# GroupNorm and windowed attention on eight cores: which engine takes which pieces of the statistics

**Trace summary.** The page is one execution under the profiler, slowest core; times in us unless marked ns, Lnnn a source line. Parts: engine busy times, 40 slices in busy tenths (PEclk is TensorE's granted clock), DMA queues, the critical chain, the costliest instruction groups (busy, mean ns, idle before and its releaser), DMA issues.

```text
span 125.8 us, 3944 instructions; the slowest of 8 cores (122.4 to 125.8 us)
## 1 busy us (share of the span) xinstructions
PE 108.3 (86%) x1673; PEld 101.0 (80%) x1673; DVE 73.2 (58%) x162; ACT 58.9 (47%) x110; POOL 62.0 (49%) x68
## 2 busy tenths in 40 slices
PE   0012959999999999999999999999999999995990
PEld 0011518899989999999999999999999998994990
DVE  1086497487108910598095919931995899794222
ACT  4064799399553953377546556623601421401000
POOL 7869940500005950189089916940694497640000
PEclk9999999599999999999999999999999999999689
DMA  3999999930000000000000000000001300045013
GB/s 63 246 268 289 319 319 318 328 135 5 0 3 16 5 0 0 5 0 5 0 5 5 3 0 5 0 5 0 5 0 62 136 0 8 0 158 223 0 68 136
DMA packets 3377, 9.88 MB, mean 79 GB/s; under 512 B 512, under 2 KB 1312, under 8 KB 3360
## 3 DMA queue, kind: packets, MB, share of 16 engines
q1 hardware_dynamic: 3360, 9.64, 24.0%
HBM read 7.18 MB, written 2.41 MB: 76 GB/s over the span
## 4 chain that ended last, share of the span: by engine, by line
PE 80%; DMA 10%; issue 3%; SPq 3%; ACT 1%; DVE 1%
PE acc L369 31%; PE acc L364 17%; PE acc L366 17%; DMA x_all<-in_x 10%; PE s_bank L383 6%; PE o_bank L402 5%; SPq L303 3%; PE acc L411 2%; PE o_bank L330 2%; ACT k_pair L512 1%; DVE x_all L583 1%
## 5 line engine op out<-in xcount | busy, mean ns | idle before, releaser
L713 POOL TENSOR_TENSOR probs<-probs,peak 128x384 f32<-128x384 f32 (+1 forms) x13 | 10.8, 833 | 35.2 <-DVE peak L553 35.2
L551 DVE TENSOR_TENSOR probs<-s_bank,mask 128x384 f32<-128x384 f32 (+1 forms) x13 | 7.2, 551 | 23.1 <-PE s_bank L383 23.1
L720 POOL TENSOR_TENSOR p_pair<-probs,inv_pair 128x768 f32<-128x768 f32 (+1 forms) x13 | 19.3, 1483 | 2.2 <-DVE inv_pair L562 0.9
L369 PE MATMUL acc<-x_hi,w_lo 128*128 128x384 f32 (+2 forms) x72 | 16.9, 343 | 0.0
L369 PE MATMUL acc<-x_hi,w_hi 128*128 128x384 f32 (+2 forms) x72 | 16.9, 343 | 0.0
L369 PE MATMUL acc<-x_lo,w_hi 128*128 128x384 f32 (+2 forms) x72 | 16.8, 341 | 0.0
L476 ACT ACTIVATE k_pair<-acc,k_bias,parity 128x384 f32<-128x384 f32 (+1 forms) x24 | 14.8, 672 | 3.9 <-PE acc L369 3.7
L726 POOL TENSOR_TENSOR x_all<-x_all,v_bias 128x384 f32<-128x384 f32 (+1 forms) x13 | 13.2, 1015 | 0.0
L369 PEld LDWEIGHTS acc<-x_lo,w_hi 128*128 128x128 f32 x72 | 13.1, 189 | 0.1
L369 PEld LDWEIGHTS acc<-x_hi,w_lo 128*128 128x128 f32 x72 | 13.1, 189 | 0.0
L369 PEld LDWEIGHTS acc<-x_hi,w_hi 128*128 128x128 f32 x72 | 13.1, 189 | 0.0
(11 more groups left out here) (79 smaller groups left out, 202.1 us busy)
## 6 DMA issues: line engine op xcount, KB each, us to landing
w_raw<-in_w SPq DMA_DIRECT2D x4, 576.0 KB, 15.2
x_all<-in_x SPq DMA_DIRECT2D x3, 576.0 KB, 7.1
out<-x_all SPq DMA_DIRECT2D x3, 576.0 KB, 3.5
x_all<-in_x SPq DMA_DIRECT2D x2, 512.0 KB, 11.5
x_all<-in_x SPq DMA_DIRECT2D x3, 256.0 KB, 12.5
x_all<-in_x SPq DMA_DIRECT2D x1, 624.0 KB, 10.3
out<-x_all SPq DMA_DIRECT2D x3, 208.0 KB, 1.9
x_all<-in_x SPq DMA_DIRECT2D x1, 240.0 KB, 12.6
```

Source lines behind the costliest of these rows:

```text
L369: mm = pe.matmul(dst, ws[wi][:, KINDS.index(kind), k, e * P:(e + 1) * P], xs[xi][:, k, last - n:last], **flags)
L713: pool.tensor_tensor(p, p, peak[0:n, t % 2, :].unsqueeze(2).to_broadcast([n, H, T]), ALU.subtract).then_inc(shifted, 1)
L720: pool.tensor_tensor(p_pair[t % 2][0:n], probs[t % 2][0:n].unsqueeze(2).to_broadcast([n, H, PAIR, T]), inv_pair[0:n, t % 2].unsqueeze(3).t ...
```

**Starting point.**

- time, median of 3 runs: 126.69 us (126.61 to 127.66)
- the profiled execution: time, span of its slowest core: 127.5 us, 125.8 us
- spans of cores 0 to 7, us: 125.8, 122.7, 122.4, 124.7, 124.1, 123.2, 123.0, 124.8
- PE, PEld busy share: 86%, 80%
- DVE, ACT, POOL busy share: 58%, 47%, 49%
- granted clock of TensorE, 21.5 to 23.0 us: 0.55 on core 0, 0.50 on core 6, 1.00 on the others
- granted clock of TensorE, 110 to 126 us: 0.89, 0.94, 0.99, 0.89, 0.88, 0.98, 0.95, 0.88 (cores 0 to 7)
- PE busy, 28 to 110 us: 82.0 of 82.0 us on every core

**Computes.**

```python
def _gn(v, G=32, eps=1e-05):                  # v: (B, T, N, C) = (4, 32, 98, 384), float32
    g = v.reshape(B_, H_, W_, G, C_ // G)
    m = jnp.mean(g, axis=(1, 2, 4), keepdims=True)
    s = jnp.var(g, axis=(1, 2, 4), keepdims=True)
    return ((g - m) / jnp.sqrt(s + eps)).reshape(v.shape)
...
qkv = (x @ w_qkv.T).reshape(B, T, N, 3, H, hd)   # H = 12, hd = 32
attn = softmax(causal(q @ k.T * hd ** -0.5))     # over the T = 32 positions, for each of the N
out = (attn @ v) @ w_proj.T + b_proj
...
x = x + attention(_gn(x))
```

**Modification.** VectorE takes mean and variance (`bn_stats`) of pieces 0, 1, 2, 3, 5 and 6 as one lot, and of 8 and 9 as a second lot. Each lot is aggregated by VectorE, and its moments are worked out by GpSimd instead of VectorE. ScalarE takes both sums of pieces 4 and 7; only pieces 10 and 11 are shared between VectorE and ScalarE. On TensorE the sums come in the order first lot, pieces 4 and 7, piece 10, second lot, piece 11, with idle matmuls between them; GpSimd no longer adds up the sums that ScalarE took alone.

```diff
@@ -54,15 +54,18 @@
 STATS_MAX = 512
 
 
-RANGED = (0, 1, 2, 3, 5)
-SCALAR_SUMMED = (4, 6)
-SUMMED = SCALAR_SUMMED + (7, 8, 9, 10, 11)
+
+LOTS = ((0, 1, 2, 3, 5, 6), (8, 9))
+RANGED = LOTS[0] + LOTS[1]
+SCALAR_SUMMED = (4, 7)
+SUMMED = SCALAR_SUMMED + (10, 11)
 assert sorted(RANGED + SUMMED) == list(range(PIECES))
 STATS = [-(-wide // STATS_MAX) if i in RANGED else 0 for i, wide in enumerate(PIECE_W)]
 STATS_AT = [sum(STATS[:i]) for i in range(PIECES + 1)]
 SCRAP = max(PIECE_W[i] for i in SUMMED)
 SUMS_WIDE = P
-RANGED_SHARE = sum(PIECE_W[i] for i in RANGED) / sum(PIECE_W)
+HALF_C = C // 2
+LOT_SHARES = [sum(PIECE_W[i] for i in lot) / sum(PIECE_W) for lot in LOTS]
 
 
...
         moments_ready = sem("moments_ready")
@@ -410,6 +412,16 @@
                 for _ in range(steps):
                     pe.matmul(acc[0][:, 0:wide], idle[:, 0:P], idle[:, 0:wide], start=True, stop=True)
 
+            def add_sums(n):
+
+                if n >= len(SCALAR_SUMMED):
+                    pe.wait_ge(vector_summed, n + 1 - len(SCALAR_SUMMED))
+                else:
+                    pe.wait_ge(scalar_summed, 2 * n + 1)
+                over_groups(group_ps[:, 0:1], off_share, sums[:, n, 0:1], start=False, stop=False)
+                pe.wait_ge(scalar_summed, n + 1 + min(n + 1, len(SCALAR_SUMMED)))
+                return over_groups(group_wide, sum_share, sums[:, n, :], start=False, stop=n == len(SUMMED) - 1)
+
 
             pe.wait_ge(member_ready, 3)
             pe.wait_ge(idle_cleared, 1)
@@ -419,23 +431,21 @@
             keep_awake(2)
             pe.wait_ge(raw_done, STATS_AT[4])
             keep_awake(2)
+            pe.wait_ge(shares_ready, 4)
+            pe.wait_ge(moments_ready, 1)
+            over_groups(group_first, lot_shares[0], moments[0][:, :], start=True, stop=False)
+            keep_awake(1)
+            add_sums(0)
+            add_sums(1)
+            keep_awake(1)
             pe.wait_ge(raw_done, STATS_AT[-1])
+            keep_awake(1, HALF_C)
+            add_sums(2)
+            pe.wait_ge(moments_ready, 2)
+            over_groups(group_first, lot_shares[1], moments[1][:, :], start=False, stop=False)
+            add_sums(3).then_inc(group_summed, 1)
             keep_awake(1)
-            pe.wait_ge(shares_ready, 3)
-            pe.wait_ge(moments_ready, 1)
-            over_groups(group_first, mean_share, moments[:, :], start=True, stop=False)
-            for n, i in enumerate(SUMMED):
-                if i not in SCALAR_SUMMED:
-                    pe.wait_ge(vector_summed, n + 1 - len(SCALAR_SUMMED))
-                    over_groups(group_ps[:, 0:1], off_share, sums[:, n, 0:1], start=False, stop=False)
-                    pe.wait_ge(scalar_summed, n + 1 + len(SCALAR_SUMMED))
-                    mm = over_groups(group_wide, sum_share, sums[:, n, :], start=False, stop=i == SUMMED[-1])
-                if n == len(SCALAR_SUMMED):
-                    pe.wait_ge(total_step, 2)
-                    over_groups(group_ps, sum_share, scalar_total[:, :], start=False, stop=False)
-            mm.then_inc(group_summed, 1)
-            keep_awake(1)
-            keep_awake(3, P)
+            keep_awake(2, HALF_C)
             for unit in PROLOGUE:
                 product(unit)
...
                 dve.tensor_scalar(below_ref[:, :], ref_ps, -1.0, None, ALU.mult).then_inc(ref_kept, 1)
                 dve.tensor_copy(ref[:, :], ref_ps).then_inc(ref_kept, 1)
-
-            def take_moments():
-
-                dve.wait_ge(ref_kept, 2)
-                aggregate(mv, STATS_AT[-1], aggregated)
-                dve.wait_ge(aggregated, 1)
-                dve.tensor_tensor(moments[:, 0:1], ref[:, :], mv[:, 0:1], ALU.subtract).then_inc(moments_step, 1)
-                dve.tensor_tensor(moments[:, 1:2], mv[:, 0:1], ref[:, :], ALU.subtract).then_inc(moments_step, 1)
-                dve.tensor_scalar(mv[:, 1:2], mv[:, 1:2], EPS / RANGED_SHARE, None, ALU.add).then_inc(moments_step, 1)
-                dve.wait_ge(moments_step, 3)
-                dve.scalar_tensor_tensor(moments[:, 2:3], moments[:, 0:1], moments[:, 0:1], mv[:, 1:2],
-                                         ALU.mult, ALU.add).then_inc(moments_ready, 1)
...
                 i, done = SUMMED[n], n - len(SCALAR_SUMMED)
@@ -655,11 +653,15 @@
                 dve.wait_ge(x_loaded[i], 16)
                 local_stats(i)
                 if i == 0:
-                    aggregate(first_mv, STATS[0], first_mean)
+                    aggregate(first_mv, slice(0, STATS[0]), first_mean)
                 if i == 2:
                     keep_ref()
-            dve.wait_ge(sums_cleared, 2)
-            take_moments()
+                if i == LOTS[0][-1]:
+                    aggregate(mvs[0], slice(0, STATS_AT[i + 1]), aggregated)
+                if i == LOTS[1][-1]:
+                    aggregate(mvs[1], slice(STATS_AT[LOTS[1][0]], STATS_AT[i + 1]), aggregated)
+            dve.wait_ge(ref_kept, 2)
+            dve.wait_ge(sums_cleared, 1)
             for n in range(len(SCALAR_SUMMED), len(SUMMED)):
                 dve.wait_ge(x_loaded[SUMMED[n]], 16)
                 sum_distance(n)
@@ -725,6 +727,19 @@
                 pool.wait_ge(kept, kept_count(("v", t, 0)))
                 pool.tensor_tensor(v_of(t)[0:n, :], v_of(t)[0:n, :], v_bias[0:n, :], ALU.subtract).then_inc(v_biased, 1)
 
+            def take_moments(i):
+
+                mv, to, before = mvs[i], moments[i], 4 * i
+                pool.wait_ge(aggregated, i + 1)
+                pool.tensor_tensor(to[:, 1:2], mv[:, 0:1], ref[:, :], ALU.subtract).then_inc(moments_step, 1)
+                pool.tensor_tensor(to[:, 0:1], ref[:, :], mv[:, 0:1], ALU.subtract).then_inc(moments_step, 1)
+                if i == 0:
+                    pool.tensor_scalar(mv[:, 1:2], mv[:, 1:2], EPS / LOT_SHARES[0], None, ALU.add).then_inc(moments_step, 1)
+                pool.wait_ge(moments_step, before + (3 if i == 0 else 2))
+                pool.tensor_tensor(to[:, 2:3], to[:, 1:2], to[:, 1:2], ALU.mult).then_inc(moments_step, 1)
+                pool.wait_ge(moments_step, before + (4 if i == 0 else 3))
+                pool.tensor_tensor(to[:, 2:3], to[:, 2:3], mv[:, 1:2], ALU.add).then_inc(moments_ready, 1)
+
             pool.memset(zero[:, :], 0.0).then_inc(cleared, 1)
 
...
             for q in range(QUADS):
@@ -754,10 +771,10 @@
                 pool.wait_ge(x_hi, b + 1)
                 at = own_tokens(b)
                 pool.tensor_tensor(xs[1][:, :, at], piece(x_all, b), xs[0][:, :, at], ALU.subtract).then_inc(x_split, 1)
-            pool.wait_ge(scalar_summed, 2 * len(SCALAR_SUMMED))
-            pool.tensor_tensor(scalar_total[:, 1:3], sums[:, 0, 0:2], sums[:, 1, 0:2], ALU.add).then_inc(total_step, 1)
-            pool.wait_ge(total_step, 1)
-            pool.tensor_scalar(scalar_total[:, 0:1], scalar_total[:, 1:2], -1.0, None, ALU.mult).then_inc(total_step, 1)
+            pool.wait_ge(ref_kept, 2)
+            pool.wait_ge(sums_cleared, 3)
+            take_moments(0)
+            take_moments(1)
             pool.wait_ge(var_ready, 1)
             pool.tensor_tensor(rstd[:, :], var[:, :], minus_half[:, :], ALU.pow).then_inc(rstd_ready, 1)
             fills = [e[:, :, BIAS_N + OWN_TOKENS:BIAS_N + OWN_TOKENS + FILL_N] for e in xs]
```

More of the change, by code:

```diff
@@ L170, in windowed_norm_attention_kernel @@
         member = sb("member", [P, P // GP, GP])
-        mean_share, sum_share, off_share = (sb(f"{name}_share", [P, P // GP, GP]) for name in ("mean", "sum", "off"))
+        lot_shares = [sb(f"lot_share{i}", [P, P // GP, GP]) for i in range(2)]
+        sum_share, off_share = (sb(f"{name}_share", [P, P // GP, GP]) for name in ("sum", "off"))
         minus_half = sb("minus_half", [P, 1])
@@ L179, in windowed_norm_attention_kernel @@
         first_mv = sb("first_mv", [P, 2])
-        mv = sb("mv", [P, 2])
+        mvs = [sb(f"mv{i}", [P, 2]) for i in range(2)]
         ref = sb("ref", [P, 1])
         below_ref = sb("below_ref", [P, 1])
-        moments = sb("moments", [P, 1 + SUMS_WIDE])
+        moments = [sb(f"moments{i}", [P, 1 + SUMS_WIDE]) for i in range(2)]
         sums = sb("sums", [P, len(SUMMED), SUMS_WIDE])
-        scalar_total = sb("scalar_total", [P, 3])
         var = sb("var", [P, 1])
@@ L230, in windowed_norm_attention_kernel @@
         vector_summed = sem("vector_summed")
-        total_step = sem("total_step")
         sums_cleared = sem("sums_cleared")
@@ L610, in aggregate @@
             def aggregate(dst, parts, done):
-                dve.wait_ge(raw_done, parts)
-                dve.bn_aggr(dst[:, :], raw[:, 0:parts, :].rearrange("p i e -> p (i e)")).then_inc(done, 1)
+                dve.wait_ge(raw_done, parts.stop)
+                dve.bn_aggr(dst[:, :], raw[:, parts, :].rearrange("p i e -> p (i e)")).then_inc(done, 1)
             def keep_ref():
@@ L740, in _ @@
             pool.wait_ge(member_ready, 3)
```

(6 more changed lines are left out.)

**Forecast.** The start of TensorE's first product was taken to set the end: sums 1.8 us later put cores 3 and 7 at 126.6 against 125.8 for the slowest now, and a likelier clock fall would add 1 to 2; forecast 127.8, range 126.0 to 129.4.

**After the run.** New time over old: 1.0346, so slower.

The changed kernel takes 130.15 us (median of 4, 129.94 to 131.53) against 126.65 us for the kernel before: a ratio of 1.0346, 95% interval 1.0196 to 1.0497. It is slower by some 3.5 us. The ratio compares the fast runs of both kernels alone, so it is not the quotient of the two medians (1.028).

A forecast was written before the change was run, and what follows sets the result against it.

The forecast's parts named there:

- The direction and the path: Chain into TensorE's first product: ScalarE's saving is lost behind TensorE's queue; slower by over 1% given 0.46.
- The step that failed: TensorE's clock at the sums: idling from 16.2 to 19.3 us makes a fall likelier on some core, adding 1 to 2.
- The start of the first lot: TensorE's first sums: they wait for piece 6, landing at 17.15, and start at 19.3 us instead of 18.3.
- The statistics and the aggregation: Piece 6 before the first lot: statistics 0.65, aggregation 0.53, with gaps ending at about 18.5 us.
- The moments on GpSimd: Before the first lot: five small operations of 0.20 in three dependent steps add some 0.8 us.
- The queue: TensorE before the first product: four pairs of sums at 0.50, two lots at 0.32, idle matmuls 1.85; together 4.5 us.
- the last sum at full clock: End of TensorE's sums: near 23.8 us, or 23.4 on core 1, 1.8 later than now.
- The strongest other way: TensorE's sums: full clock on all cores and moments a microsecond earlier end them near 21.3, for 125.2 us; no separate chance.

**Why the prediction was wrong.**

The direction and the path were right: the end follows the start of the first product, and ScalarE's saving is lost behind TensorE's own queue (the sums and idle matmuls that it works through in order ahead of that product), which waits for a first lot that is ready late. The time was forecast at 127.8 us, at most 129.4, and came at 130.15.

**The step that failed** is the one on the clock. The prediction saw that TensorE would lie idle from 16.2 to 19.3 us, and said that this "makes a fall of its clock at the sums more likely on some core", which "would add 1 to 2". It treated the fall as a chance on top and worked out the queue at full clock. It is the main cause of the 3.5 us: with the idle stretch ahead of the first lot the clock went from 2.4 to 1.2 GHz on all eight cores of the profiled execution, and most of the queue ran at that level. In the mean of the cores that cost 2.47 us, and it came on every core. With the stretch filled by four more idle matmuls, and nothing else changed, the queue took 3.87 instead of 6.34 us in the mean of the cores, and the ratio to the kernel before went from 1.0346 to 1.0080 (128.58 us). The reverse shows the same: the kernel before with an idle stretch put ahead of its sums took 129.85 us, with the same late start but the stretch filled 127.53 us, and as it was, on that chip, 127.02 us.

**The start of the first lot** was reckoned 1.0 us later than in the kernel before; it was 1.3 later in the mean of the cores (19.55 against 18.21). The statistics and the aggregation were sized well. The moments on GpSimd were reckoned at 0.8 us and took 1.2: its operations start at 18.89, 19.03, 19.30, 19.62 and 19.89 on core 3, so that a dependent step takes 0.27 to 0.32 and not 0.20. VectorE takes 0.55 for its version of them (17.64 to 18.19 on core 0 of the kernel before). The Trainium skill's page "GPSIMD Engine Reference" (opening) calls VectorE roughly 2 times faster for ordinary elementwise arithmetic. The trace has about that ratio for the moments as a whole, 1.2 against 0.55, but with five operations against four; a single operation differs only by 0.19 against 0.16.

**The queue** was reckoned at 4.5 us at full clock; where it ran so, it took 3.87. Every term was too high: the 1.48 us read for idle matmuls of 768 columns holds a tail, and one of 384 columns occupies TensorE for 0.65; a pair of sums takes 0.44 instead of 0.50, a lot 0.22 to 0.25 instead of 0.32. With a start that was later than reckoned and a queue that was shorter, the last sum at full clock was through at 23.68 in the mean, where 23.4 to 23.8 had been reckoned: two errors that cancel, which is luck.

**The sum.** In the mean of the cores the first product came 3.93 us later. Of that 1.34 is the later first lot, 0.29 the longer queue (3.87 with the stretch filled against 3.58), and 6.34 - 3.87 = 2.47 the clock; 0.17 came back behind the sums, where two cores of the kernel before had run their idle matmuls at half clock. The span of the slowest core grew less, from 125.8 to 128.6 us, although its first product came 4.18 later (25.06 on core 0 before, 29.24 on core 3). The rest lies near the end, where the clock of core 0 had fallen once more and that of core 3 in the changed kernel had not; from the first product to the end they took 100.7 and 99.4 us. Their stretches, core 0 before, then core 3 of the changed kernel:

```profile
118.00:122.00 4.00, 4.00 (x16) 0.67 0.14 53
```

```profile
118.00:122.00 4.00, 2.45 (x67) 1.00 0.37 151
```

**The strongest other way**, that the idle matmuls would keep the clock full on all cores, failed because in the changed kernel they stand behind the wait and not in it, and the moments came later than reckoned and not earlier. With the idle matmuls between the sums taken out, the queue was shorter (4.28 us), but the clock stayed low longer, on four cores into the first product, and the kernel took 129.57 us, 1.0147 times the kernel before.

Open is why two cores of the kernel before lost their clock during the sums while TensorE had matmuls in hand, and why one core kept it, with the moments on VectorE, after 1.57 us of idleness, where the others lost it after 1.92 to 3.05; no run here takes that apart.

**What to carry to other kernels.**

When work is moved so that TensorE gets its next input later, look at what it does in the meantime: here a late start cost next to nothing in the kernel before as long as TensorE was busy until then, and the half clock behind an idle stretch cost 2.5 us in the changed one. An idle matmul that is to keep the clock belongs into the wait, tied to an event that falls within it; behind the wait it lengthened the queue here, by 1.58 us at full clock (3.87 against 2.29), and did not keep the clock. And where an engine takes a queue in order, the first item must not be the one that is ready last: with clock and idle matmuls mended, the relief of ScalarE still gained nothing, because the first lot, which waited for more pieces and for GpSimd, started 1.81 us later, and the queue was only 1.29 shorter.

**What the hardware showed that was not expected.**

- Small float32 matmuls feel the clock in full: a weight of 128 x 128 with 1 column and one with 128 columns together occupied TensorE for 0.44 us at full clock (20.33 to 20.77 on core 3, with the stretch filled) and 0.86 at half (21.87 to 22.73 on core 1 of the changed kernel).
- The clock took long to come back under work without a pause: on core 3 of the changed kernel TensorE was busy from 20.23 on, and the sums at 25.96 still ran at the slow pace (0.78). On cores 2, 5 and 7 it was at 1.00 from 24 us on.
- The clock need not fall within the idle stretch itself: on cores 3, 5 and 7 of the changed kernel it was 1.00 from 18 to 20 us, with TensorE idle all that time, and 0.56 to 0.63 from 20 to 22 us, where the sums had begun at 20.10 to 20.24.
- The clock also fell near the end, on four cores of the kernel before (0, 3, 4 and 7: 0.67 to 0.73 in a stretch of 4 us between 114 and 122 us) and on three of the changed one (2, 5 and 7: 0.57 to 0.69). These cores took 100.7 to 101.0 us from the first product to the end, the others 99.2 to 99.6. (The 0.94 to 0.99 that the table of the kernel before has for cores 1, 2, 5 and 6 come from the time behind their last matmuls: from 114 to 122 us they had 1.00.) So 1.5 us between two cores of one execution can lie there.
- On the kernel before with the idle stretch, a core that waited 4.43 us had its clock at 0.50 up to 28 us, into the idle matmuls behind the last sum.
